# Two more fifths of the adjacency product beside the similarities, and a plain f32 late stage

**Profiler page.** The page is one execution under the profiler, slowest core; times in us unless marked ns, Lnnn a source line. Parts: engine busy times, 40 slices in busy tenths (PEclk is TensorE's granted clock), DMA queues, the critical chain, the costliest instruction groups (busy, mean ns, idle before and its releaser), DMA issues.

```text
span 3223.5 us, 29318 instructions
## 1 busy us (share of the span) xinstructions
PE 2688.0 (83%) x10690; PEld 1829.5 (57%) x10690; DVE 2604.7 (81%) x1425; ACT 1493.3 (46%) x1494; POOL 1169.8 (36%) x577
## 2 busy tenths in 40 slices
PE   1345678999999998888899999999999958767775
PEld 1222233344777776555577777667777636655664
DVE  7988888777989997999988788888888837656664
ACT  1210000002777775444566666666666545444552
POOL 0000000000000000000166666455555688888887
PEclk8677899999999999999999999999999989888887
DMA  9999999898999883000044444333433478787773
GB/s 362 357 358 371 373 371 362 341 342 313 356 344 348 333 318 132 0 0 1 29 150 152 154 153 148 129 124 138 140 137 140 163 272 323 283 296 265 291 292 123
DMA packets 150030, 748.45 MB, mean 232 GB/s; under 512 B 16529, under 2 KB 49554, under 8 KB 65938
## 3 DMA queue, kind: packets, MB, share of 16 engines
q1 hardware_dynamic: 131906, 722.65, 59.8%
q0 software_dynamic: 8192, 16.79, 1.7%
q10 hardware_dynamic: 9808, 7.34, 0.7%
HBM read 725.75 MB, written 20.97 MB: 232 GB/s over the span
## 4 chain that ended last, share of the span: by engine, by line
PE 45%; DVE 21%; POOL 17%; DMA 10%; issue 5%; ACT 1%; SPq 0%; DVEq 0%; POOLq 0%; ACTq 0%
POOL gat L586 14%; DMA ring<-at_blocks 9%; PE psum L1107 7%; DVE i_all L1022 6%; PE psum L1196 6%; DVE v_all L1015 5%; PE psum L1197 5%; PE psum L1200 5%; PE psum L1231 4%; PE psum L1232 3%; PE psum L1240 3%; DVE acc L875 3%; DVE ring_lo L906 3%; PE psum L1147 3%; PE psum L1203 3%
## 5 line engine op out<-in xcount | busy, mean ns | idle before, releaser
L577 POOL TENSOR_TENSOR ring_lo<-ring,a_hi 128x1024 fp32r<-128x1024 f32 x256 | 617.0, 2433 | 755.7 <-ACT a_hi L748 755.7
L769 ACT ACTIVATE row<-psum,nsq_col 128x1536 f32<-128x1536 f32 (+1 forms) x384 | 534.7, 1398 | 520.6 <-PE psum L1203 443.0
L1015 DVE MAX8 v_all<-row 128x8 f32<-128x8192 f32 x64 | 556.0, 8688 | 183.3 <-ACT row L769 183.3
L875 DVE TENSOR_TENSOR acc<-acc,ring 128x2048 f32<-128x2048 f32 x224 | 513.9, 2294 | 81.0 <-DMA ring<-at_blocks 75.2
L1022 DVE FIND_INDEX8 i_all<-v_all,row 128x8 uint32<-128x8192 f32 x64 | 555.8, 8684 | 0.0
L1107 PE MATMUL psum<-ring,hw 128*128 128x512 f32 x896 | 442.2, 651 | 117.7 <-DMA ring<-at_blocks 117.5
L586 POOL DMA_INDIRECT gat<-w_table,i_all x256 | 456.0, 1781 | 75.7 <-issue 75.7
L1196 PE MATMUL psum<-z_hi 128*128 128x512 f32 x1024 | 437.8, 428 | 47.1 <-ACT row L769 45.2
L566 POOL TENSOR_TENSOR diag<-ident,deg 128x512 f32<-128x512 f32 x16 | 28.3, 1769 | 1198.6 <-PE psum L1175 1118.5
L1197 PE MATMUL psum<-z_lo,z_hi 128*128 128x512 f32 x1024 | 409.7, 400 | 0.0
L1107 PEld LDWEIGHTS psum<-ring,hw 128*128 128x128 f32 x896 | 181.4, 208 | 368.2 <-issue 277.8
(11 more groups left out here) (133 smaller groups left out, 3626.1 us busy)
## 6 DMA issues: line engine op xcount, KB each, us to landing
ring<-at_blocks SPq DMA_DIRECT2D x592, 1024.0 KB, 5.1
ring_more<-at_blocks SPq DMA_DIRECT2D x64, 1024.0 KB, 5.9
partials<-part_out SPq DMA_DIRECT2D x32, 256.0 KB, 2.0
part_in<-partials SPq DMA_DIRECT2D x32, 256.0 KB, 6.5
hw_table<-hw_out ACTq DMA_DIRECT2D x4, 1024.0 KB, 8.8
xs<-x SPq DMA_DIRECT2D x16, 256.0 KB, 6.9
gat<-w_table,i_all POOLq DMA_INDIRECT x256, 5.0
out<-outs SPq DMA_DIRECT2D x16, 256.0 KB, 6.2
```

The source lines that it names most:

```text
L577: nc.gpsimd.tensor_tensor(block_lo[:, here], block[:, here], high3(k, hf).bitcast(f32), ALU.subtract).then_inc(pool_lo_made, 1)
L769: nc.scalar.activation(rows[t % 2][:, start * SLAB:(start + size) * SLAB], bank(GROUP_BANKS * (n % 2), size), ACT.Identity, scale=2.0, bia ...
L875: nc.vector.tensor_tensor(acc[:, :], acc[:, :], ring[:, pos % RING, :], ALU.add).then_inc(added, 1)
L1015: nc.vector.max(v_all[:, t, :], rows[t % 2][:, :]).then_inc(max_found, 1)
```

**Timings so far.**

- median time: 3225.87 us
- profiled execution, its own time: 3226.6 us
- its span: 3223.5 us
- mean granted TensorE clock: 0.925
- TensorE matmul busy: 2688.0 us (83%)
- VectorE busy: 2604.7 us (81%)
- ScalarE busy: 1493.3 us (46%)
- GpSimd busy: 1169.8 us (36%)
- DMA, mean over the span: 232 GB/s

**Reference program.**

```python
h = jnp.maximum(_layernorm(x, axis=-1), 0.0)
def _lap_mul(A, x):
    d = 1.0 / jnp.sqrt(jnp.sum(A, axis=-1))
    return d[:, None] * (A @ (d[:, None] * x))
z = _lap_mul(A, h) @ W1 + b1
z = jax.nn.leaky_relu(z, negative_slope=0.1)
sq = jnp.sum(z * z, axis=-1)
d2 = jnp.maximum(sq[:, None] + sq[None, :] - 2.0 * (z @ z.T), 0.0)
S = jnp.exp(-jnp.sqrt(d2 + 1e-10) / 2.0)
S = jnp.where(ranks < 4, S, 0.0)          # the 4 most similar rows of each row
out = x + _lap_mul(S + A, h) @ W2 + b2
```

**Change tried.** The weights w are cut in 8 parts of 8 tiles, five of them early: 160 blocks of the second product (156 beside the similarities, in five runs, and 4 just after) instead of 128. The early partial sums of one slab are accumulated in one HBM buffer by DMAs that GpSimd issues. GpSimd makes all low parts of early blocks. The 96 late blocks are not split: four plain f32 matmuls each, straight from the loaded block, in a ring of 12 blocks. There are four gather buffers instead of two, each with places for x and b2 beside the four gathered rows. VectorE adds the early sum, scales the gathered rows in one broadcast multiplication a slab, and sums the six addends in one reduction. The stores of w, the loads of x and of the early sums and the stores of the output are issued by ScalarE's queue.

```diff
-PARTS = 4
...
-EARLY_PARTS = 2
+EARLY_PARTS = 5
 EARLY_BLOCKS = EARLY_PARTS * PART_QUADS * SLABS
 EARLY_GROUPS = EARLY_PARTS * SLABS
-RUNS = ((PART_TILES + 4, 41), (43, TILES))
-HELD = 8
+EARLY_TILES = EARLY_PARTS * PART_TILES
+RUNS = ((12, 22), (22, 33), (33, 43), (43, 54), (54, TILES))
+HELD = 4
 AHEAD = 3
-LATE_RING = 8
-LATE_HIGHS = 8
-POOL_LOWS = EARLY_BLOCKS + HELD
+LATE_RING = 12
+GATS = 4
+ADDENDS = TOPK + 2
...
+        w_late = at(r3, "w_late", [P, TILES - EARLY_TILES, D])
+        oT = [at(r3 + 12288 + 2048 * i, f"oT{i}", [P, SLAB]) for i in range(2)]
+        GAT_BYTES = 4 * QT * ADDENDS * D
+        outs = [at(r3 + 16384 + GAT_BYTES + 2048 * i, f"outs{i}", [P, QT, D]) for i in range(2)]
...
+        a_hi = at(r6, "a_hi", [P, HIGHS, HALF], f32r)
+        gat = [at(offset, f"gat{i}", [P, QT, ADDENDS, D])
+               for i, offset in enumerate((r4, r4 + GAT_BYTES, r3 + 16384, r6))]
...
                 if k < RING:
                     sp.wait_ge(halves, (READS2 - RING + k + 1) * HALVES + HALF_CREDIT)
-                elif slot < RING:
-                    last = k - RING if k < EARLY_BLOCKS + RING else k - LATE_RING
-                    sp.wait_ge(halves, products3(last))
-                elif k < EARLY_BLOCKS + LATE_RING:
+                elif k < EARLY_BLOCKS:
+                    sp.wait_ge(halves, products3(k - RING))
+                elif late(k) < LATE_RING - RING:
                     sp.wait_ge(score_ps, TILES * NCHUNKS)
+                elif late(k) < LATE_RING:
+                    sp.wait_ge(halves, products3(EARLY_BLOCKS - RING + slot))
                 else:
-                    sp.wait_ge(halves, products3(k - LATE_RING))
...
+            load_hw2(1)
...
+                done, i = divmod(k - RING, EARLY_BLOCKS // EARLY_PARTS)
+                if i == 0 and 1 <= done < EARLY_PARTS - 1:
+                    load_hw2(done + 1)
+                group, i = divmod(k - 6, PART_QUADS)
+                if i == PART_QUADS - 1 and 0 <= group < SLABS:
+                    store_part(group)
+            sp.wait_ge(row_free, TILES - 1)
+            sp.dma_start(w_late[:, :, :], hw2_tiles[:, EARLY_TILES:TILES, :]).then_inc(hw2_late_loaded, 16)
+            for k in range(EARLY_BLOCKS, READS3):
                 load3(k)
...
-            for k in range(POOL_LOWS):
-                block, block_lo = block3(k)
+            def add_part(group):
+
+                slab = group % SLABS
+                pool.wait_ge(part_saved, group + 1)
+                part_kept(pool, group - 2)
+                nc.gpsimd.dma_start(partials[:, slab * SLAB:(slab + 1) * SLAB], part_out[:, group % 2, :],
+                                    accum_op=ALU.add).then_inc(part_added[group % 2], 16)
+
+            for k in range(EARLY_BLOCKS):
+                block = block3(k)
                 for hf in range(HALVES):
                     here = slice(hf * HALF, (hf + 1) * HALF)
                     pool.wait_ge(hi_made, (READS2 + k) * HALVES + hf + 1)
-                    nc.gpsimd.tensor_tensor(block_lo[:, here], block[:, here], high3(k, hf).bitcast(f32),
+                    nc.gpsimd.tensor_tensor(ring_lo[:, k % RING, here], block[:, here], high3(k, hf).bitcast(f32),
                                             ALU.subtract).then_inc(pool_lo_made, 1)
-
-            pool.wait_ge(w_stored, 16 * PARTS)
+                group, i = divmod(k - 3, PART_QUADS)
+                if i == PART_QUADS - 1 and group >= SLABS:
+                    add_part(group)
+            for group in range((EARLY_BLOCKS - 3) // PART_QUADS, EARLY_GROUPS):
+                add_part(group)
+
+            pool.wait_ge(row_free, TILES)
+            for i in range(GATS):
+                nc.gpsimd.tensor_copy(gat[i][:, :, TOPK + 1, :], b2all[:, :].unsqueeze(1).to_broadcast([P, QT, D])
+                                      ).then_inc(b2_placed, 1)
+            pool.wait_ge(w_stored, 16 * (EARLY_PARTS + 2))
             for slab in range(SLABS):
-                if slab >= 2:
-                    pool.wait_ge(near_made, slab - 1)
+                if slab >= GATS:
+                    pool.wait_ge(near_made, slab - GATS + 1)
                 for c in range(QT):
                     for k in range(TOPK):
                         nc.gpsimd.indirect_dma_start(
-                            gat[slab % 2][:, c, k, :], None, w_table[:, :],
+                            gat[slab % GATS][:, c, k, :], None, w_table[:, :],
                             bass.IndirectOffsetOnAxis(ap=i_all[:, slab * QT + c, k:k + 1], axis=0)
-                        ).then_inc(gathered[slab % 2], 16)
-                pool.wait_ge(xs_loaded[slab % 2], 16 * (slab // 2 + 1))
-                nc.gpsimd.tensor_tensor(xs[slab % 2][:, :, :], xs[slab % 2][:, :, :],
-                                        b2all[:, :].unsqueeze(1).to_broadcast([P, QT, D]), ALU.add).then_inc(xs_made, 1)
+                        ).then_inc(gathered[slab % GATS], 16)
...
+            def store_w(part):
+                act.dma_start(w_tiles[:, part_slice(part), :], w_part[part % 2][:, :, :]).then_inc(w_stored, 16)
+
...
             def w_high(part):
-                w, w_hi, _ = w_of(part)
                 act.wait_ge(w_made, part + 1)
-                nc.scalar.activation(w_hi[:, :, :], w[:, :, :], ACT.Copy).then_inc(w_hi_made, 1)
+                store_w(part)
+                nc.scalar.activation(w_part_hi[part % 2][:, :, :], w_part[part % 2][:, :, :],
+                                     ACT.Copy).then_inc(w_hi_made, 1)
...
             for k in range(EARLY_BLOCKS - HELD, EARLY_BLOCKS):
-                if k % PART_QUADS == 0 and k > EARLY_BLOCKS - HELD:
-                    save_part(group_of(k - 1))
-                if k + 2 < EARLY_BLOCKS:
-                    high_parts3(k + 2)
-            w_high(EARLY_PARTS)
+                high_parts3(k)
+            act.wait_ge(w_made, EARLY_PARTS + 1)
+            store_w_late(slice(EARLY_TILES, TILES - PART_TILES))
+            save_part(EARLY_GROUPS - 2)
             save_part(EARLY_GROUPS - 1)
             similarities(PARTS - 1)
             roots(PARTS - 1)
-            w_high(PARTS - 1)
-
...
+
+            def load_x(slab):
+                act.dma_start(gat[slab % GATS][:, :, TOPK, :], x_tiles[:, slab * QT:(slab + 1) * QT, :]
+                              ).then_inc(xs_loaded[slab % GATS], 16)
+
+            def load_part(slab):
+                act.dma_start(part_in[slab % GATS][:, :], partials[:, slab * SLAB:(slab + 1) * SLAB]
+                              ).then_inc(part_loaded[slab % GATS], 16)
+
+            def store_out(slab):
+                act.wait_ge(outs_made, slab + 1)
+                act.dma_start(out_tiles[:, slab * QT:(slab + 1) * QT, :], outs[slab % 2][:, :, :]
+                              ).then_inc(out_stored[slab % 2], 16)
+
+            act.wait_ge(w_made, EARLY_PARTS + 2)
+            store_w_late(slice(TILES - PART_TILES, TILES))
+            for slab in range(GATS):
+                load_x(slab)
+            for i in range(2):
+                part_kept(act, EARLY_GROUPS - 2 + i)
+            for slab in range(GATS):
+                load_part(slab)
+
+            for slab in range(SLABS):
+                if slab:
+                    store_out(slab - 1)
+                    if slab - 1 + GATS < SLABS:
+                        act.wait_ge(near_made, slab)
+                        load_x(slab - 1 + GATS)
+                        act.wait_ge(oT_made, slab)
+                        load_part(slab - 1 + GATS)
+            store_out(SLABS - 1)
...
+            scale_w_late(slice(TILES - PART_TILES, TILES))
+
+            def add_early(slab):
+                dve.wait_ge(late_done, late(final3[slab]) + 1)
+                dve.wait_ge(part_loaded[slab % GATS], 16 * (slab // GATS + 1))
+                if slab >= 2:
+                    dve.wait_ge(oT_ps, slab - 1)
+                nc.vector.tensor_tensor(oT[slab % 2][:, :], bank(slab % 4), part_in[slab % GATS][:, :],
+                                        ALU.add).then_inc(oT_made, 1)
+
+            def sum_near(slab):
+                g = gat[slab % GATS]
+                if slab == 0:
+                    dve.wait_ge(kern_scaled, PARTS)
+                dve.wait_ge(gathered[slab % GATS], 16 * GATHERS * (slab // GATS + 1))
+                nc.vector.tensor_tensor(g[:, :, 0:TOPK, :], g[:, :, 0:TOPK, :],
+                                        kern[:, slab * QT:(slab + 1) * QT, :].unsqueeze(3
+                                            ).to_broadcast([P, QT, TOPK, D]), ALU.mult).then_inc(near_scaled, 1)
+                dve.wait_ge(near_scaled, slab + 1)
+                dve.wait_ge(xs_loaded[slab % GATS], 16 * (slab // GATS + 1))
+                if slab == 0:
+                    dve.wait_ge(b2_placed, GATS)
                 else:
-                    dve.wait_ge(oT_ps, slab + 1)
-                    dve.wait_ge(mix_step, slab + 1)
-                    if slab >= 2:
```

(156 more changed lines are left out.)

129 lines of the change are left out of this document (24 added, 105 removed).

**Outcome.** The kernel now needs 5.0% less time.

The kernel after takes 3064.9 us (median of four runs, 3057.09 to 3067.57) against 3224.07 us before in the same series: ratio 0.9503, 95% interval 0.9481 to 0.9524, so about 159 us or 5% faster. Its profiled execution took 3067.57 us, its span is 3065.6 us, and the mean granted TensorE clock is 0.948.

The account below looks back on a forecast made before the run. The prediction took TensorE to bound the similarities and GpSimd's gathers the last stage. Gathers start at 2675, plus 384 for them, 12 of tail and 3 outside the span: 3074 us, given as 3075, between 3020 and 3155.

Parts of the forecast that it names:

- the gathers bound the late stage: Last stage, 2661 to 3211 us before the change: bound by GpSimd's 256 gathers, 14% of the span in the chain of waits.
- a gather is long because VectorE subtracts beside it: Last stage: a gather takes 0.94 us where VectorE rests, 11.97 us beside its subtractions; plain f32 blocks need no subtraction.
- the rival, GpSimd's own work: Last stage: long gathers may be GpSimd's own work on its full ring; kernel about 3250 us; slower in all 0.09.
- 16 slabs at 24 us, 384 us: Gathers after the change: 20 us a slab plus perhaps 4 us held by scaling and sum; 384 us where 550 were.
- The gathers' start near 2675 us: Between similarities and last stage: the first gather starts near 2675 us, 14 us later than before.
- the 2635 forecast: End of the similarities stage with the added blocks and weight parts: near 2635 us.
- 40 us to all that lies between them and the first gather: After the similarities: last part's index search, roots and store take about 40 us, where 101 us were.
- 36 more blocks beside the similarities for 65 us, and three more weight parts for 10: Similarities stage: added blocks cost 96 us of TensorE, 31 us absorbed; three more weight parts cost about 10 us.
- 3.95 us of TensorE for a plain f32 block: Last stage: 96 late blocks at 3.95 us each take TensorE 379 us, nearly as long as the gathers.

**Why the prediction was right, and where its terms were off.**

The main cause: before the change VectorE made the low parts of the late blocks, 240 subtractions with both operands in SBUF, and GpSimd's gathers were held up beside them. The shortest proof is the kernel before with one operand of those subtractions read from idle PSUM banks instead of SBUF (same count, size and place, but not the right low parts): it took 3072.3 us, a ratio of 0.9532, where the whole change gives 0.9503. The gathers' busy time went from 456.0 to 284.6 us in it, and to 265.3 us with the change, which has no late subtraction at all. Two thirds of what the gathers lost before, 143 of 213 us, lay in 13 gathers held for about 12 us each. They went with the SBUF operand, but why those were held for a whole burst of subtractions, and others for one or two, stays open.

**That the gathers bound the late stage** was right. They took from 2661 to 3212 us before and from 2709 to 3052 us after; 551 - 343 = 208 us were won there and 48 lost ahead of it, and their difference, 160 us, is the 159 us of the result.

**That a gather is long because VectorE subtracts beside it** was right. The forecast read it from one gather of 11.97 us beside a burst of subtractions from 2986.85 to 2998.28 us, and from 0.94 us where VectorE rested. That was coincidence in time, and the rival, GpSimd's own work, was not excluded by it, as the long gather came back in 13 of the 16 slabs with the same length to 0.02 us. Eight added subtractions a slab in the kernel after settled it: with two SBUF operands the kernel took 3118.2 us, with one of them in PSUM 3070.9 us, at the same VectorE load of 146 us. These bursts delayed a gather by about 1 us, from 0.95 to 1.96 us; they did not bring the hold of 11.97 us back.

The Trainium skill, SBUF — State Buffer, section "Who interferes with whom", says that a VectorE instruction with two SBUF inputs contends with a GpSimd instruction that reads SBUF, and that one with at most one SBUF input, outside the 2-port perf modes, does not. This case fits both sentences, if the gather, which takes its row numbers from i_all in SBUF, is such a reader, which no run here shows by itself: 1.96 us against 0.95 us a gather. The same section has `tensor_reduce` never contending on trn2; here gathers stayed at 0.95 us beside a reduction of 5.44 us.

**16 slabs at 24 us, 384 us** was too long; it was 343, 21.4 us a slab. The forecast took about 4 us of hold a slab for the scaling and the sum. Only the scaling multiplication, which reads two SBUF operands, holds a gather, by 1 to 2 us; the sum took 5.4 us but holds nothing.

**The gathers' start near 2675 us** was the step that missed: it was 2709 us. The similarities ended at 2628 us, near the 2635 forecast. The forecast gave 40 us to all that lies between them and the first gather, since GpSimd's low parts there would fall from 23 halves of a block to 8. The trace before has 32 such halves, and 8 after, so that reading was off too; but the stretch took 81 us for other reasons, two things that the sum did not have. The scaling of the first 16 late weight tiles ran beside GpSimd's last low parts and took 15.05 us:

```profile
2637.01 15.05 DVE L975 TENSOR_TENSOR w_late<-w_late,deg 128x2048 f32<-128x2048 f32 x1
```

GpSimd's low parts ended at 2649.9 us, and the multiplication two microseconds later, as if it had been held until then. But being beside them does not explain it alone. Before the change one such multiplication took 2.28 us with GpSimd idle, and the other 3.45 us beside sixteen of GpSimd's low parts:

```profile
2562.33 41.54 POOL L577 TENSOR_TENSOR ring_lo<-ring,a_hi 128x1024 fp32r<-128x1024 f32 x16 [11.77 <-ACT a_hi L748]
2570.45 3.45 DVE L993 TENSOR_TENSOR w_late<-w_late,deg 128x2048 f32<-128x2048 f32 x1 [0.41 <-DMA w_late<-hw_table]
```

The cause of the 15 us stays open; no run took it apart. Worse, the store of the last part of w was issued at 2666.85 us and landed 42 us later, as the chain of waits shows (start us, us, what):

```profile
2665.68 1.15 DVE w_late L975
2666.85 42.11 DMA w_table<-w_late
```

It shared the DMA engines with the late blocks' loads of 1 MB, which fill a ring of 12. With the loads behind the first 12 held back until the store was done, the gathers started at 2669 us and the kernel took 3026.2 us. So two errors cancelled by luck, 34 us too early for the start and 41 us too long for the gathers, and the forecast of 3075 us lies nearer to the measured 3064.9 us than its terms deserve.

**36 more blocks beside the similarities for 65 us, and three more weight parts for 10** was right in size: the last scores came 67 us later. What the move is worth was left open in the sum. In the kernel as changed it is worth nothing: with 128 early blocks instead of 160 the kernel took 3057.5 us, ratio 0.9477 (0.9446 to 0.9507), its late stage filled by TensorE and DMA instead of bound by the gathers. It may be worth something once the gathers start early: with 160 early blocks and the loads held back the kernel took 3026.2 us; 128 with the loads held back were not run.

**3.95 us of TensorE for a plain f32 block** was too much. At a granted clock of 1.00 the kernel after took 3.5 us for one:

```profile
3006.03 7.03 PE L1220 MATMUL psum<-ring,w_late 128*128 128x512 f32 x16
```

That is 7.03 us for two blocks (16 records). The 3.95 is the mean of the first sweep, part of which ran at a lower granted clock: 24 blocks at 4.8 us each up to 400 us, where the clock was 0.75, and 88 at 3.7 us behind, where it was 0.95. Nothing hung on it, as the gathers were longer.

**What to carry to other kernels.**

Before GpSimd's gathers are called slow, look at what VectorE does in the same microseconds: an instruction with both operands in SBUF held them up here, and one with an operand in PSUM, or a reduction, did not. Reading one operand of VectorE's subtractions from PSUM was worth as much as rewriting the stage (3072.3 us against 3064.9), though that kernel did not have the right values in PSUM, and what it costs to bring them there was not measured. And a small store that everything waits for should go ahead of large loads that only fill a ring: holding back the loads moved the whole end by 40 us here.

**What the runs showed of the hardware.**

- A gather issued beside back-to-back subtractions of two SBUF operands took 1.96 us, against 0.95 us beside subtractions with one operand in PSUM; with its pause it lasts as long as two subtractions of 1.145 us. VectorE itself was not slowed: 1.216 us against 1.211 us a subtraction.
- In one pattern, seen 13 times before the change, a single gather was held for some 11.97 us under ten such subtractions. The bursts of eight did not do that, with their waits satisfied early or late; what makes the difference is not known.
- A 0.5 MB store took 42 us from issue to landing while the DMA engines carried 1 MB loads at full share (396 GB/s in that stretch), and 6.5 us with the loads held back. The 1 MB store ahead of it took 46.0 and 19.9 us.
- The conflict may run the other way too, but its size is not understood: a VectorE multiplication of 128x2048 beside GpSimd's subtractions took 15.05 us in the kernel after, another 3.45 us beside such subtractions before the change, and one with GpSimd idle 2.28 us. It was seen in the traces and not tested alone.
